# Centred rows by one matmul, head 0 fed inside SBUF, and the decoder's self-attention moved into the last encoder heads

### Which function is being tuned?

```python
# D, H, hd, Q, T = 128, 16, 8, 100, 1444; fp32; x [100,128] is the target, ctx [1444,128] the source
x = src                                              # encoder: T = 1444 rows
x = x + _mha(_ln(x, n1), _ln(x, n1), ..., eb)        # eb: relative bias, 16 heads, 1444 x 1444
h = _ln(x, enc_n2_s, enc_n2_b)
x = x + (relu(h @ ff1.T + b1) @ ff2.T + b2);  memory = x
yn = _ln(tgt, dec_n1);  y = tgt + _mha(yn, yn, ..., sb + causal)       # decoder: 100 rows
y = y + _mha(_ln(y, dec_n2), memory, ..., cb)
h = _ln(y, dec_n3);  y = y + (relu(h @ dff1.T + db1) @ dff2.T + db2)
# then: scores of the 100 rows, the top 10 attend to ctx by a last attention (16 heads)
# and are put back into y
def _ln(x, s, b):
    m = mean(x);  v = mean((x - m) ** 2);  return (x - m) * rsqrt(v + 1e-6) * s + b
```

### What does the change do?

- **Norms.** One matmul with I - 1/D gives the centred rows in a PSUM bank. ScalarE squares them out of the bank, and VectorE multiplies the bank by scale and inverse deviation and adds the shift. This is done chunk by chunk, for the encoder's two norms and the decoder's three; constants for the first come through ScalarE's DMA queue.
- **Head 0.** Its queries and keys are copied from the pieces in SBUF to its slot by 12 transfers, and the first bias group, the strips and the stores are reordered; the projections use banks of their own. The shift of head 0 is sent ahead of the loads of heads 1 to 3.
- **Late weights.** The weights of the tail are loaded in pieces between heads, no more in one transfer of 1536 KB ahead of them.
- **Decoder self-attention.** Its steps on TensorE and ScalarE are put behind tiles 8 to 23 of the last two heads (tile 12 is the first of head 15), and VectorE does its part after the last maximum. Its norm is made after head 0's pieces. Only the last attention's keys and values stay in head 0's score pass. The output matmuls in the tail are unchanged.

The same order of chunks is used in the encoder's second norm, in the tail: centre, variance and feed-forward of a chunk no longer wait for all three chunks. The diff, cut to its core:

```diff
-DECODER_TENSOR = (0,) * 5 + (10, 11, 15, 16, 20, 20, 21, 21, 22, 22, 23, 23, 25, 27, 29, 31, 33, 35)
-DECODER_VECTOR = (0,) * 8 + (20, 31, 32)
+LAST_ATTENTION = (8, 12, 16, 20, 24, 28)
+DECODER_TENSOR = (8, 10, 11, 12, 13, 17, 18, 20, 21) + (22,) * 4 + (23,) * 4
+DECODER_SCALAR = (8,) + (14,) * 3 + (15,) * 3 + (16,) * 3 + (17,) * 3 + (18,) * 3 + (19, 19, 22)
...
-        mean_ps, var_ps = ([bank[:, i, :] for i in banks] for banks in ((0, 1, 2), (3, 4, 5)))
-        q_ps, k_ps, v_ps = ([bank[:, i, :] for i in banks] for banks in ((0, 3, 0), (1, 4, 1), (2, 5, 2)))
-        (mean_in, w_in, row_in, vec_in, early_in, rest_in, edge_in, y_in, self_in, ind_in, line_in, levelled, line_step, fall_step, fall_made, v_zero, mean, centred, squared, var, logged, dev, scaled, normed, q_mm, k_mm, v_mm, q_out, k_out, v_out,
+        centred_ps, var_ps = ([bank[:, i, :] for i in banks] for banks in ((0, 1, 2), (3, 4, 5)))
+        q_ps, k_ps, v_ps = ([bank[:, i, :] for i in banks] for banks in ((0, 1, 2), (6, 3, 5), (7, 4, 6)))
...
-        smean_ps, svar_ps = bank[:, 6, :], bank[:, 7, :]
-        s_bank, kl_bank, vl_bank, av_bank = (4, 5, 6, 7), 5, 6, 4
+        scentred_ps, svar_ps = bank[:, 7, 0:Q], bank[:, 7, Q:2 * Q]
+        s_bank, kl_bank, vl_bank, av_bank = (0, 1, 2, 3), 4, 5, 0
+
+        def first_queries(s):
+            piece = qp[s][0:HD, :, :].rearrange("p c x -> p (c x)")[:, 0:T]
+            return m.queries[0][3 * HD * s:3 * HD * s + 3 * HD, 0:T], piece.unsqueeze(1).to_broadcast([HD, 3, T])
+
+        def first_keys(s, r):
+            return m.keys[0][3 * HD * r + s:3 * HD * r + 3 * HD:3, :], kp[s][0:HD, :, :].rearrange("p c x -> p (c x)")[:, 0:T]
...
-            for c, t0, w in encoder_chunks():
-                for s, (q_ready, k_ready) in enumerate(((q1, k1), (q2, k2), (q3, k3))):
-                    sp.wait_ge(q_ready, c + 1)
-                    sp.dma_start(m.d_qp[:, s, :, t0:t0 + w], qp[s][:, c, 0:w]).then_inc(qk_st[c], 16)
-                    sp.wait_ge(k_ready, c + 1)
-                    sp.dma_start(m.d_kp[:, :, s, t0:t0 + w], kp[s][:, c, 0:w]).then_inc(qk_st[c], 16)
-            for c in range(NC):
-                sp.wait_ge(qk_st[c], 96)
-            load_scored(sp, m, 0)
-            load_strip(sp, m, 1)
-            step_group_stores(sp, m, 0)
+            for s, (q_ready, k_ready) in enumerate(((q1, k1), (q2, k2))):
+                sp.wait_ge(q_ready, NC)
+                sp.dma_start(*first_queries(s)).then_inc(first_in, 16)
+                sp.wait_ge(k_ready, NC)
+                for r in range(3):
+                    sp.dma_start(*first_keys(s, r)).then_inc(first_in, 16)
+            for s in range(3):
+                if s == 2:
+                    sp.wait_ge(q3, NC)
+                    sp.wait_ge(k3, NC)
+                sp.dma_start(m.d_qp[:, s, :, :], qp[s][:, :, :].rearrange("p c x -> p (c x)")[:, 0:T]).then_inc(qk_st, 16)
+                sp.dma_start(m.d_kp[:, :, s, :], kp[s][:, :, :].rearrange("p c x -> p (c x)")[:, 0:T]).then_inc(qk_st, 16)
             sp.wait_ge(v_out, NC)
             sp.dma_start(m.d_v.rearrange("h p x -> p h x"), v[:, :, :, :].rearrange("p h t d -> p h (t d)")).then_inc(v_st, 16)
+            step_group_stores(sp, m, 0)
+            sp.wait_ge(qk_st, 96)
             load_scored(sp, m, 1)
             sp.wait_ge(v_st, 16)
             load_near(sp, m, 0)
+            step_group_stores(sp, m, 1)
...
-            sp.dma_start(m.w[:, early:], m.inputs["w"][:, early:]).then_inc(rest_in, 16)
+
+            place_shift(0)
+            sp.wait_ge(maxed, NA)
...
+                if 2 <= u < 2 + LATE_PIECES:
+                    at = early + LATE_WIDTH * (u - 2)
+                    sp.dma_start(m.w[:, at:min(at + LATE_WIDTH, 128 * NW)], m.inputs["w"][:, at:min(at + LATE_WIDTH, 128 * NW)]).then_inc(rest_in, 16)
...
+            def centre(c, t0, w):
                 pe.wait_ge(x_in[c], 16)
-                nc.tensor.matmul(mean_ps[c][:, 0:w], m.mean_w[:, :], x[:, t0:t0 + w], start=True, stop=True).then_inc(mean, 1)
-            pe.wait_ge(y_in, 16)
-            n1.tensor_mean(pe, m.y, smean_ps)
-            for c, t0, w in encoder_chunks():
+                nc.tensor.matmul(centred_ps[c][:, 0:w], m.centre[:, :], x[:, t0:t0 + w], start=True, stop=True).then_inc(centred, 1)
+
+            def variance(c, t0, w):
                 pe.wait_ge(squared, c + 1)
                 nc.tensor.matmul(var_ps[c][:, 0:w], m.mean_w[:, :], sq[:, t0:t0 + w], start=True, stop=True).then_inc(var, 1)
-            n1.tensor_var(pe, svar_ps)
+
+            chunks = encoder_chunks()
+            pe.wait_ge(centre_in, 16)
+            centre(*chunks[0])
+            pe.wait_ge(mean_in, 16)
...
+            pe.wait_ge(v_out, 1)
+            n1.tensor_centre(pe, m.y, scentred_ps)
+            n1.tensor_var(pe, svar_ps)
...
+                pe.wait_ge(maxed, NA * H)
+                pe.wait_ge(self_in, 64)
+                nc.tensor.matmul(bank[:, 0, 0:Q], m.weight("s_q"), n1.out[:, :], start=True, stop=True).then_inc(sq_mm, 1)
...
+                if n == 0 and u:
+                    pe.wait_ge(m.loaded[j], SCORED_DMAS * 16 * scored_loads(u))
+                elif n == 0:
+                    pe.wait_ge(first_in, 16 * 12)
...
+                    for _ in range(DECODER_TENSOR.count(NT * (u - H + 2) + t)):
+                        next(decoder_steps)
...
+            attention_steps, decoder_steps = last_attention(), decoder()
             for n in range(NA + A_EACH * A_AHEAD):
-                for _ in range(DECODER_TENSOR.count(n)):
-                    next(decoder_steps)
+                if n in LAST_ATTENTION:
+                    next(attention_steps)
                 first_pass(*divmod(n, NA))
 
-            pe.wait_ge(biased_o, 1)
...
+            act.dma_start(m.centre[:, :], m.inputs["centre"]).then_inc(centre_in, 16)
+            act.dma_start(m.mean_w[:, :], m.inputs["mean"]).then_inc(mean_in, 16)
+            act.dma_start(m.eps[:, :], m.inputs["eps"]).then_inc(vec_in, 16)
+            act.dma_start(m.vec[:, :], m.inputs["vec"]).then_inc(vec_in, 16)
...
+            def square(c, t0, w):
                 act.wait_ge(centred, c + 1)
-                nc.scalar.activation(sq[:, t0:t0 + w], xc[:, t0:t0 + w], ACT.Square).then_inc(squared, 1)
-            n1.scalar_square(act)
-            act.wait_ge(vec_in, 32)
-
-            for c, t0, w in encoder_chunks():
+                nc.scalar.activation(sq[:, t0:t0 + w], centred_ps[c][:, 0:w], ACT.Square).then_inc(squared, 1)
+
+            def deviation(c, t0, w):
                 act.wait_ge(var, c + 1)
                 nc.scalar.activation(rstd[:, t0:t0 + w], var_ps[c][:, 0:w], ACT.Ln, bias=m.eps[:, 0:1]).then_inc(logged, 1)
-            n1.scalar_log(act, svar_ps)
-            for c, t0, w in encoder_chunks():
                 act.wait_ge(logged, c + 1)
                 nc.scalar.activation(rstd[:, t0:t0 + w], rstd[:, t0:t0 + w], ACT.Exp, scale=-0.5).then_inc(dev, 1)
-            n1.scalar_exp(act)
-            for c, t0, w in encoder_chunks():
-                act.wait_ge(scaled, c + 1)
-                nc.scalar.activation(xn[:, t0:t0 + w], xc[:, t0:t0 + w], ACT.Identity, scale=m.column("e_n1s"), bias=m.column("e_n1b")).then_inc(normed, 1)
-            n1.scalar_normed(act)
+
+            chunks = encoder_chunks()
+            square(*chunks[0])
+            act.wait_ge(vec_in, 32)
+            deviation(*chunks[0])
+            square(*chunks[1])
+            square(*chunks[2])
+            deviation(*chunks[1])
+            deviation(*chunks[2])
...
+            act.wait_ge(q3, NC)
+            act.dma_start(*first_queries(2)).then_inc(first_in, 16)
+            act.wait_ge(k3, NC)
+            for r in range(3):
+                act.dma_start(*first_keys(2, r)).then_inc(first_in, 16)
+            n1.scalar_square(act, scentred_ps)
+            n1.scalar_dev(act, svar_ps)
+            act.wait_ge(left_step, 8)
+            step_group_scalar(nc, act, m, 1)
...
+            def decoder():
+
+                act.wait_ge(sk_mm, 1)
+                nc.scalar.activation(sk_[:, :], bank[:, 1, 0:Q], ACT.Identity, bias=m.column("s_bk")).then_inc(sk_out, 1)
+                yield
+                act.wait_ge(topped, 1)
+                for h in range(H):
+                    nc.scalar.activation(sprobs[:, h, :], sprobs[:, h, :], ACT.Exp, bias=stop[:, h:h + 1], accum_out=stotal[:, h:h + 1]).then_inc(expd, 1)
+                    yield
...
+                    for _ in range(DECODER_SCALAR.count(NT * (u - H + 2) + t)):
+                        next(decoder_steps)
...
-                nc.vector.tensor_tensor(xc[:, t0:t0 + w], xc[:, t0:t0 + w], rstd[:, t0:t0 + w], ALU.mult).then_inc(scaled, 1)
-            n1.vector_scale(dve)
-            dve.wait_ge(vec_in, 32)
+                nc.vector.scalar_tensor_tensor(out=xn[:, t0:t0 + w], in0=centred_ps[c][:, 0:w], scalar=m.column("e_n1s"), in1=rstd[:, t0:t0 + w], op0=ALU.mult, op1=ALU.mult).then_inc(scaled, 1)
```

(97 more changed lines are left out.)

260 lines of the change are left out of this document (114 added, 146 removed).

### What does the profiler show before the change?

The page is one execution under the profiler, slowest core; times in us unless marked ns, Lnnn a source line. Parts: engine busy times, 40 slices in busy tenths (PEclk is TensorE's granted clock), DMA queues, the critical chain, the costliest instruction groups (busy, mean ns, idle before and its releaser), DMA issues. The chain is left out here.

```text
span 697.2 us, 12947 instructions; the slowest of 8 cores (688.8 to 697.2 us)
## 1 busy us (share of the span) xinstructions
PE 617.3 (89%) x4841; PEld 300.5 (43%) x4841; DVE 496.4 (71%) x1529; ACT 393.8 (56%) x589; POOL 27.4 (4%) x53
## 2 busy tenths in 40 slices
PE   5549869999999999999999999999987589699676
PEld 2337423444444444444444444444422234388546
DVE  5748845998988988989989889889800333589431
ACT  5531664666666666666666666666676065278421
POOL 3300000000000000000000000000000004000000
PEclk9755757999999999999999999999999589889867
DMA  6856450424404224224134043130000311211000
GB/s 170 181 114 182 132 102 1 108 46 132 96 25 118 60 59 120 52 67 109 40 90 98 22 118 76 46 82 2 4 6 1 99 45 24 87 77 65 1 0 4
DMA packets 28983, 49.87 MB, mean 72 GB/s; under 512 B 13013, under 2 KB 21785, under 8 KB 26857
## 3 DMA queue, kind: packets, MB, share of 16 engines
q1 hardware_dynamic: 28921, 49.04, 27.9%
HBM read 42.13 MB, written 6.07 MB: 69 GB/s over the span
## 5 line engine op out<-in xcount | busy, mean ns | idle before, releaser
L741 DVE CUSTOM_DVE_ANT_0 p_bank<-p_bank,strip 121x484 f32<-121x484 f32 (+2 forms) x576 | 362.5, 689 | 64.5 <-PE p_bank L402 64.4
L598 ACT ACTIVATE work<-p_bank 121x968 f32<-121x968 f32 x192 | 187.6, 977 | 159.2 <-PE p_bank L431 140.5
L402 PE MATMUL p_bank<-keys,queries 72*121 72x484 bf16 (+2 forms) x576 | 174.5, 405 | 12.9 <-DMA keys<-d_kp 7.4
L422 PE MATMUL p_bank<-queries,keys 111*121 111x484 bf16 (+2 forms) x576 | 156.9, 381 | 13.4 <-DMA queries<-d_shift 6.7
L448 PE MATMUL p_bank<-work,values 121*32 121x361 f32 (+1 forms) x1536 | 155.1, 474 | 0.6 <-ACT work L600 0.6
L402 PEld LDWEIGHTS p_bank<-keys,queries 72*121 72x121 bf16 (+1 forms) x576 | 67.2, 140 | 145.9 <-DVE tops L741 102.4
L422 PEld LDWEIGHTS p_bank<-queries,keys 111*121 111x121 bf16 (+1 forms) x576 | 69.3, 135 | 95.0 <-ACT work L598 40.5
L600 ACT ACTIVATE work<-p_bank 121x476 f32<-121x476 f32 x192 | 107.9, 562 | 0.0
L741 DVE DVE_READ_ACCUMULATOR2_ANT tops<- 121x1 f32 (+1 forms) x576 | 81.0, 141 | 0.0
L431 PE MATMUL p_bank<-band,turn_in 108*32 108x284 bf16 (+13 forms) x1088 | 59.4, 256 | 0.0
L448 PEld LDWEIGHTS p_bank<-work,values 121*32 121x32 f32 (+1 forms) x1536 | 43.4, 111 | 1.3 <-ACT work L598 1.2
(11 more groups left out here) (242 smaller groups left out, 436.2 us busy)
## 6 DMA issues: line engine op xcount, KB each, us to landing
strip<-in_line SPq DMA_DIRECT2D x16, 1311.6 KB
queries<-d_qp SPq DMA_DIRECT2D x16, 203.1 KB
keys<-d_kp SPq DMA_DIRECT2D x16, 203.1 KB
t_krows<-d_kc SPq DMA_DIRECT2D x14, 203.1 KB
t_cbias<-in_cross_line SPq DMA_DIRECT2D x4, 564.1 KB
d_step<-step_rows SPq DMA_DIRECT2D x12, 135.4 KB
keys<-d_step SPq DMA_DIRECT2D x16, 101.5 KB
w<-in_w SPq DMA_DIRECT2D x1, 1536.0 KB, 10.0
```

Of the source, the lines that this page charges most:

```text
L402: nc.tensor.matmul(a_ps[0:rows, n % A_BANKS, 0:w], m.queries[j][0:NPROD, KT * t:KT * t + rows], m.keys[j][0:NPROD, CH * c:CH * c + w], sta ...
L422: far = nc.tensor.matmul(b_ps[0:rows, c, 0:CW[c]], m.keys[j][0:ROWS, KT * t:KT * t + rows], m.queries[j][0:ROWS, CH * c:CH * c + CW[c]], s ...
L598: nc.scalar.activation(out[:, 0:CH * LOW].rearrange("p (c x) -> p c x", c=LOW), b_ps[0:rows, 0:LOW, 0:CH], ACT.Exp).then_inc(low_exp, 1)
L741: nc.vector.tensor_tensor_reduce(out=block_ps, in0=block_ps, in1=m.strip[i][0:rows, x0:x0 + w], scale=1.0, scalar=-3e38, op0=ALU.add, op1= ...
```

### What were the times without the change?

| what | value |
|---|---|
| median of three runs | 699.28 us (697.86 to 700.85) |
| profiled execution, slowest core | 699.28 us, span 697.2 us |
| TensorE, VectorE, ScalarE busy | 617.3, 496.4, 393.8 us |
| 30 to 50 us: TensorE busy, granted clock | 5.63 us of 20, 0.50 then 0.67 |
| 30 to 40 us: share of the DMA engines | 0.95 |
| 150 to 500 us: TensorE busy, granted clock | 347.3 us of 350, 1.00 |
| 500 to 540 us: TensorE, VectorE, ScalarE busy | 32.27, 5.18, 27.11 us |

### What was expected?

The start of head 0's exponent pass was taken to set the end. Gains 5 + 11 + 5 + 7 = 28 us, less 4; 699.3 - 24 + 7 - 2.5 = 680, less 1 for freer projection banks: 679 us, range 669 to 690.

### What happened to the run time?

Change in run time: -4.1%.

The changed kernel takes 670.45 us (median) against 699.26 us of the kernel before in the same job: a ratio of 0.9592, 95% interval 0.956 to 0.9624, or 28.8 us less. Its slowest core has a span of 667.6 us. In a few executions of either kernel the cores of one half of the chip had a lower granted clock and the time was longer (721.6 us once for the changed kernel); the ratios leave these out.

The account below looks back on a forecast made before the run.

Parts of the forecast that it names:

- the start of head 0 sets the end: Encoder's heads: later heads follow at a fixed pace, so an earlier head 0 shortens the end unless a queue gives it back.
- The sending of head 0's shift: Before head 0's exponents: shift ready at 81.8 us waits behind the large weight load; loading that late cuts 14 us to 7.
- The score pass: Head 0's score maxima: without decoder attention between them, the 36 need some 24 us instead of 29, a 5 us gain.
- The norm: First chunk's norm before the first projection at 16.4 us: loses mean subtraction, a scaling and ScalarE's normalising pass, 5 us.
- The way of head 0's operands: Last key piece to first score matmul: staying inside SBUF instead of through DRAM cuts the wait from 17 us to about 6.
- busy DMA queues: Ahead of head 0: same stores and bias strips in less time, keeping some 4 us of the 28 us gain.
- the price of the decoder attention in the last heads: Last two heads: about 4 us for exponentials and sum reads, about 3 more for TensorE's small products and ScalarE's copies.
- the tail: Norms in the kernel's tail: perhaps 2.5 us saved.
- The rival: Head 0's start: DMA queues set it, only 5 us won; last-head attention stalls cost 12; about 706 us; slower outcome 0.03.

### Why the time fell more than predicted

**The main cause was named: the start of head 0 sets the end.** Averaged over the cores, head 0's first exponential starts at 73.1 us and not at 97.6; the way from there to the last head's result stays at 439.6 against 439.2 us, and the rest of the kernel is 3.4 us shorter. So 24.5 of the 27.5 us by which the mean span fell are the earlier start, and the time fell from 699.3 to 670.5 us, inside the predicted range of 669 to 690 but 8.5 us under the forecast of 679. On the way to this start the prediction had 28 us less 4.

**Two of its terms were near.** The sending of head 0's shift was priced at 14 us down to 7: it is 7.3 us now, from 64.5 to 71.75. But TensorE no longer waits for it: it makes the scores of head 1 in that time, without a wait before the first exponent matmul, so the size is right and the 7 us are not what they were taken for. Nor was it the large weight load that the queue waited for last: in the kernel before the weights, issued at 64.45 us, landed some 10 us later, and the queue's last wait ahead of the shift, 5.5 us, was for a table of 128 KB issued at 80.2 us. The score pass was to lose 5 us: from its first matmul to the turned shift it takes 25.5 us, where it took 31.2. The prediction took all 24.3 us of VectorE's waiting for decoder attention between the blocks; of that wait, between 25 and 110 us, 7.1 us lie ahead of the first block and 12.0 behind the start of the exponents, and 5.2 us between the blocks of head 0, which is the size that it used.

**Two were too large, and a deduction covered them.** The norm was to bring the first projection 5 us forward; it came 2.0 us earlier, the last key piece 2.3. The way of head 0's operands was to fall from 17 us to 6; it is 8.1, from 30.9 to 38.95. The four terms together are 4 us too many (28 against 24.3), and were offset by 4 us taken off for busy DMA queues, which the trace does not show as a loss of its own. The sum of 24 came out right by luck, and not each term.

**The step that failed is the price of the decoder attention in the last heads.** It was put at 7 us on top of the heads. The last 15 tiles and the end behind them are 4.5 us longer, and the heads as a whole grew by only 0.4 us, since TensorE's clock was at its full 2.4 GHz sooner after head 0 began. On core 7 before the change the granted clock stayed at 0.50, the lower level of 1.2 GHz, from 96 to 114.9 us with TensorE busy all the time, and ScalarE's tiles there took 4.2 us instead of 2.26; on core 5 after it the clock is back at 78.0 us, 6.2 us into the exponents. In both profiles the clock had fallen while TensorE was waiting for VectorE between score blocks. Averaged over the cores TensorE stood at half clock for 12.2 us behind head 0's first exponential, and for 4.2 after the change. Each of these us costs 0.46 us by the tiles' times (1 - 2.26 / 4.18), so the 8.0 us are worth an estimated 3.7. The prediction had no term for the clock: its sum was too high by 2.5 us for the attention, by some 4 us for the clock, and by 1 us in the tail (3.4 us against 2.5).

**Why the clock came back sooner is open.** An idle gap of 6.7 us ahead of the exponents, which the change removed, looked like the reason. With that gap filled by 17 matmuls in the kernel before, the clock on the slowest core was still at 0.50 until 120 us, and over the eight cores it came back at 109.7 us in the mean, as without the filler; yet that kernel's ratio was 0.9934 (0.9886 to 0.9981), so a small share of the gap is not ruled out. The cores of one execution of the kernel before differ among themselves, as full clock returned between 102 and 117 us; in the changed kernel all eight had it between 76 and 79 us, and with only the norms' old arithmetic put back it was between 78 and 88 us. The Trainium skill ("TensorE: Matmul & The Clock Gate", What's actually happening) says that the ramp varies from run to run; here it varies among the cores of one execution too.

**What the prediction did not see: the parts don't add, they uncover each other.** It priced each part by the wait that it had in the kernel before and added them. Three chains ended close together there: the score pass with the turned shift at 81.8 us, the sync queue, which reached the shift at 88.5, and ScalarE's bias rows, done at 98.2. Sending the shift ahead of the loads in the kernel before, with the bias stores right behind it, gave 699.1 against 699.2 us: the first exponent matmul came at 90.6 us, and the first exponential only at 100.1, when ScalarE was done with its bias rows. With the bias stores left behind the loads it was even 722.4 us, as ScalarE waited 21.4 us for them. The same reordering taken out of the changed kernel cost 17 us (691.7 us). Feeding head 0 through DRAM again cost 10 us (684.4 us), and putting decoder attention back into head 0 cost 11 us (685.3 us), where it no longer hides behind a trip through DRAM. These three with 9 us for the norms' old arithmetic (678.3 us) are 47 us by the ratios, for a change that saves 28.8; counted by head 0's first exponential alone, the four are 49.7 us for a change that moves it by 24.5. The sum was saved by the fact, which is luck, that the change moves all the chains, ScalarE's bias rows too, which the prediction never mentioned: they end at 68.6 us now, just ahead of the exponents at 71.75.

**The rival was real, but not here.** It said that the queues, not the chain of waits, set head 0's start, and forecast 706 us. With the old order of the queue put back they do, at 88 us instead of 72 (691.7 us); the change had also reordered the queue.

### What carries over to other kernels?

Before a start-up phase is shortened, list for the first instruction of the steady part everything that has to be done by then, on every engine and in every DMA queue's order, with the time at which each is done. The gain is bounded by the latest that the change does not move, so a part alone can bring nothing (here 699.1 against 699.2 us) and be worth 17 us once the others are gone. Work that is free in a wait has to move when the wait goes, and the end of a pipelined loop, where one engine has run out of work, can be a cheap place for it (here 4.5 us, where it took 16.2 us of head 0's start). And when a part is compared by the time of a whole kernel, take the clock out first: here it moved the heads by up to 3.7 us without any change to their work.

### What did the runs show of the hardware?

- TensorE can work without a break for 18.9 us (96.0 to 114.9) at a granted clock of 0.50 before it has the full clock; in the changed kernel it was 12.9 us (65.1 to 78.0). With the idle gap filled in the kernel before it stood at 0.50 on one core from 84 to 120 us, with TensorE busy for 34.5 of these 36 us. The cores of one execution of the kernel before differ by up to 15 us in when the clock comes back.
- What the half clock costs is steady: the heads' time less 0.46 us for each us at 0.50 behind the first exponential is the same within 0.3 us on all eight cores of every profile, and within 0.4 us across profiles with the same work in the heads.
- One DMA queue in program order can hold four transfers of about 2 KB back for 16.7 us (64.9 to 81.6) that the next engine is waiting for, at the end with the DMA engines nearly idle: their share was 0.36 from 64.9 to 74 us and 0.07 from 76 to 80 us. This is the changed kernel with the old order of that queue.
